# The expert layer's first norms and residual, placed in the last steps of the attention ahead of it

## The chip, the cores and the metric

The kernel runs on one core of a Trainium2 chip. The metric is the device time of one execution in microseconds, over all of its stages; the median of the runs counts. The core has five engines with a queue each: TensorE (PE, matmuls; its weight loads are shown as PEld), VectorE (DVE), ScalarE (ACT), GpSimd (POOL) and SyncE (SP, which issues the DMAs here). They run on their own and wait for each other by semaphores.

## The reference

A small vision transformer of four layers on x of 4 batches, 512 tokens and 256 channels: a token mixer and a sparse attention, an attention with sixteen heads and an expert layer behind it (layer 1), two layers more. The change lies in layer 1:

```python
h = h + _L1_attn_ref(_layernorm(h, axis=-1), L1_attn_wq, ..., L1_attn_gamma, L1_attn_beta, L1_attn_pe)
h = h + _L1_ffn_ref(_layernorm(h, axis=-1), L1_ffn_sim_matrix, L1_ffn_gates, L1_ffn_q_proj, ...)
...
    flat = hidden_states.reshape(b * t, c)
    logits = _normalize(flat, -1) @ _normalize(sim_matrix, 0) - jax.nn.sigmoid(gates)
    gated = jax.nn.relu(logits)
```

The attention's result, its own input with positions added included, is normalised over the channels and scaled by gamma and beta before it is added to h. h is then normalised again, turned, and multiplied with the normalised similarity matrix for the routing weights `rw` of 16 experts. The projections q, k and v of all experts are summed by `rw`, a causal attention of width 64 runs on the sums, and the output projection is weighted by `rw` again.

## The kernel before

The four batches are four blocks of 512 tokens; one block is 4 tiles (TPB = 4) of 128 tokens on the partitions, with 256 channels each, so a block of h or x is 128 x 1024. The program is a row of stages. Each stage is a block with one instruction list per engine, written out by hand, and a barrier stands between stages: no engine starts the next list before all have ended the one ahead. Within a list the order is the order of the code, and a wait holds everything behind it on that engine. `Chain.link` lets an engine wait for its own last write.

**attention** for layer 1 (names `a_...`) runs 16 steps (CORE_STEPS; 4 batches by 4 groups of 4 heads; step n is batch n // 4, group n % 4), each with 4 tiles `kt`. In a tile, TensorE makes scores of 128 keys by 512 queries (`columns`, L661), ScalarE takes their exponential (L1233), TensorE multiplies with the values (L682). Beside it, 6 tiles ahead (LEAD), TensorE makes scores by rows (L644) and VectorE takes their maxima (L966). The column scores take turns in three PSUM banks and the row scores in two pairs of banks, so a matmul waits for the exponential three before it and a row pair for the maxima two before it. ScalarE copies the maxima's row (L1171), GpSimd spreads it over the heads (L1283, `spread_rows`), and TensorE waits for that at the start of each step. `back_to_tokens` (L984, L986) brings the heads of the last step back, and `output` (L914) adds the output projection to `a_x`, for batch 3 at the very end. `add_bias` (L1297) is GpSimd's. At step 12 SyncE issues the loads of the expert layer's weights (`more.load`, 6 DMAs, the largest 3 MB). At its end GpSimd waits for them and broadcasts three rows to all partitions (`more.spread`, L1984: the gates, gamma, beta). Batch 0 of `a_x` is final since step 6, and the kernel doesn't touch batch 0 of h in the last steps.

**mixture** (names `m_r_...`) is the expert layer. VectorE's list begins with batch 0: statistics of `a_x` (L2342, L2345), the square of the similarity matrix (L2381), normalisation (L2351), gamma (L2362), beta (L2365), the sum into h (L2366), statistics of h, and the scaled copy `m_r_xsb`. ScalarE makes the deviations in between (L2248, L2256, L2258). TensorE sums the squares over the channels (L2200), turns the scaled copy (L1954), ScalarE copies it out (L2266), and TensorE makes the logits (L2105). GpSimd meanwhile clears retired semaphores and makes two constants, `lower` (L2072, L2075) and `selb` (L2071, L2080). Then VectorE routes (L2393 and around, some 27 small instructions) and gathers: 12 groups per batch, each a matmul pair (L2116) and on VectorE a product with `rw` (L2456) and a sum (L2463). For batches 1 to 3 the norms stand between the gathers of the batch before, and GpSimd adds beta and the residual.

Of the kernel before, what the change touches and what calls it, by code (L numbers as in the profile page):

```python
# [390 lines left out]
def attention(k, c, name, h, src, pre, w, out_mode, mask, x=None, ctx_out=None, more=None, load_here=False, then=None):  # L391
# [8 lines left out]
    last_rows = max(u for key, u in row.items() if key[0] == "max")  # L400
    scratch = nc.dram_tensor(f"{name}_scratch", [B, 3, 2, C, T], BF16, kind="Internal").ap()
# [18 lines left out]
    with stage(k, name, sems, bufs) as s:  # L420
# [370 lines left out]
        def _(dve):  # L791
# [330 lines left out]
        def _(act):  # L1122
# [130 lines left out]
        def _(pool):  # L1253
# [715 lines left out]
def mixture_weights(k, ctx, gamma, beta):  # L1969
# [10 lines left out]
    m.loads = 16 * 6  # L1980

    def spread():
        for buf in (m.gates, gamma, beta):
            nc.gpsimd.partition_broadcast(buf[:, :], buf[0:1, :], P).then_inc(m.rows, 1)  # L1984

# [33 lines left out]
def mixture(k, c, h, y1, gamma, beta, m, spin):  # L2019
# [6 lines left out]
            "rt", "rc", "at", "ac", "bc", "md", "y", "yd", "low", "sel", "simsq", "nps", "simsd", "simn"]  # L2026
    bufs = [("stt", TPB * 6, F32), ("mv", TPB * 2, F32), ("sdv", TPB, F32), ("rsv", TPB, F32),
            ("xsb", 2 * G4, F32), ("xfb", 2 * CT * T, F32), ("nn", TPB, F32),
# [6 lines left out]
            ("lower", E * E, F32), ("selb", EH, BF16), ("sqb", CT * E, F32), ("rn", E, F32)]  # L2035
    with stage(k, "m_r", sems, bufs) as s:
        xs, xf = ([t_[:, i * G4:(i + 1) * G4] for i in range(2)] for t_ in (s["xsb"], s["xfb"]))
# [14 lines left out]
        def _(pool):  # L2052
            clear_retired(k, pool)

            def residual(b):
                pool.wait_ge(s["g1"], b + 1)
# [33 lines left out]
        def _(pe):  # L2090
            def turn(b):
                pe.wait_ge(s["nd"], b + 1)
                if b:
# [104 lines left out]
            pe.wait_ge(s["simsq"], 1)  # L2198
            for i in range(CT):
                mm = nc.tensor.matmul(s.ps[:, 2, 0:E], c.ones[:, :], s["sqb"][:, i * E:(i + 1) * E], start=i == 0,  # L2200
# [44 lines left out]
        def _(act):  # L2245
            def first_deviation(b):
                act.wait_ge(s["var1"], b + 1)
# [1430 lines left out]
```

## Time and profile before

| | us |
|---|---|
| median of 3 runs | 2116.67 (2115.79 to 2121.64) |
| the profiled execution, its own time | 2117.82 |
| its span in the trace | 2115.7 |
| TensorE / VectorE / ScalarE / GpSimd busy | 1818.4 / 1449.8 / 859.9 / 268.6 |
| attention of layer 1, then the expert layer | from about 610 and from 924 |

A timeline row gives the start in us, the length, the engine, the line, the operation with what it writes and reads, the shape, and how many instructions are merged; in brackets stands the idle time of the engine before it and what ended it. A row of the windows view gives the stretch, its length, for PE, PEld, DVE, ACT and POOL the busy time with the number of instructions, then the granted clock of TensorE as a share of full speed (1.00 is 2.4 GHz, 0.50 is 1.2), the share of the DMA engines and GB/s. "issue" as a releaser means that the engine waited for nothing that the profile shows. Lengths of several merged instructions overlap a little with what follows.

### The profile page before, as it was taken

What the parts mean: (1) busy time and instruction counts of PE and PEld (TensorE: products, weight loads), DVE (VectorE), ACT (ScalarE), POOL (GpSimd) and SP (SyncE); (2) the same over time, 40 slices, a digit from 0 to 9 for tenths busy, and PEclk for the clock granted to TensorE, in tenths of its full rate; (3) what the DMA queues carried; (4) which work ended last, traced back from release to release, by engine and by line L of the source; (5) the groups of instructions that cost most, each with busy time, mean ns of one, the idle gap of its engine ahead of it and who ended that gap; (6) DMA issues with size and microseconds to landing.
All of it is one profiled execution on the core that took longest, in us unless ns stands there. A gap on an engine that the chain in (4) does not pass through costs nothing. (4 is left out here: it accounts for less than half of the span.)

```text
span 2115.7 us, 24507 instructions
## 1 busy us (share of the span) xinstructions
PE 1818.4 (86%) x8480; PEld 1007.8 (48%) x8548; DVE 1449.8 (69%) x2814; ACT 859.9 (41%) x1496; POOL 268.6 (13%) x349
## 2 busy tenths in 40 slices
PE   7779989795388999969999988989878998899797
PEld 6534545442262333334455565657634554444365
DVE  5377787546957777749876456679776665499724
ACT  1245445358616666641221113422245555522332
POOL 3001112100001111121010000000014445100200
PEclk9889999898698999979999999999979999999899
DMA  6143121000014221300000010000033232000000
GB/s 220 38 94 76 45 73 46 1 0 0 10 50 105 75 68 53 110 16 0 1 0 0 1 45 1 1 20 1 1 99 87 67 87 72 1 0 0 1 11 30
DMA packets 88861, 85.02 MB, mean 40 GB/s; under 512 B 13717, under 2 KB 83875, under 8 KB 88484
## 3 DMA queue, kind: packets, MB, share of 16 engines
q1 hardware_dynamic: 88740, 83.46, 14.1%
q8 instruction: 69, 1.13, 0.2%
q14 instruction: 52, 0.43, 0.1%
HBM read 62.44 MB, written 20.97 MB: 39 GB/s over the span
## 5 line engine op out<-in xcount | busy, mean ns | idle before, releaser
L1233 ACT ACTIVATE a_pt<-a_ps 128x512 f32<-128x512 f32 (+1 forms) x608 | 327.2, 579 | 267.2 <-PE a_ps L661 132.8
L966 DVE TENSOR_REDUCE a_nmf<-a_ps 128x2 f32<-128x1024 f32 (+2 forms) x224 | 253.7, 1145 | 82.8 <-PE a_ps L644 41.5
L644 PE MATMUL a_ps<-a_ks_,a_qs 96*128 96x512 bf16 (+3 forms) x768 | 254.0, 343 | 45.6 <-DVE a_nmf L966 12.0
L661 PE MATMUL a_ps<-a_qs,a_ks_ 128*128 128x512 bf16 (+3 forms) x711 | 228.3, 328 | 3.5 <-POOL a_qs L1283 1.9
L2116 PE MATMUL m_r_ps<-m_wq,m_r_xfb 128*128 128x512 f32 x384 | 174.8, 602 | 1.8 <-DVE m_r_prod L2456 1.8
L682 PE MATMUL a_ps<-a_pt,a_vsb 128*32 128x512 f32 (+3 forms) x1536 | 163.6, 498 | 7.2 <-POOL a_pt L1290 4.2
L661 PEld LDWEIGHTS a_ps<-a_qs,a_ks_ 128*128 128x128 bf16 x768 | 75.0, 98 | 178.5 <-ACT a_pt L1233 83.0
L1283 POOL COPY a_qs<-a_mrow 32x2048 bf16<-32x2048 bf16 x48 | 91.6, 1908 | 533.4 <-ACT a_mrow L1171 533.3
L956 DVE CUSTOM_DVE_ANT_0 a_ps<-a_ps,a_maskb 128x128 f32<-128x128 f32 (+3 forms) x256 | 118.8, 520 | 37.6 <-PE a_ps L644 28.8
L644 PEld LDWEIGHTS a_ps<-a_ks_,a_qs 96*128 96x128 bf16 x768 | 74.7, 99 | 120.7 <-DVE a_nmf L966 43.0
L3207 PE MATMUL i_s_ps<-i_s_xfb,i_wx 128*128 128x512 f32 x256 | 115.1, 592 | 0.0
L549 PE MATMUL a_ps<-a_xfb,a_wqk 128*128 128x512 f32 x192 | 99.8, 658 | 15.1 <-DVE a_wks L1047 5.8
L2116 PEld LDWEIGHTS m_r_ps<-m_wq,m_r_xfb 128*128 128x128 f32 x384 | 70.9, 192 | 81.1 <-issue 75.7
L1825 PE MATMUL f0d_ps<-f_down,f_U 128*128 128x256 f32 x192 | 46.1, 406 | 57.4 <-DVE f_U L1785 55.5
L2456 DVE TENSOR_TENSOR m_r_prod<-m_r_ps,m_r_rwb 128x1024 f32<-128x1024 f32 x48 | 58.6, 1220 | 47.8 <-PE m_r_ps L2116 47.0
L664 PE MATMUL a_ps<-a_maskt,identb 128*128 128x512 bf16 (+3 forms) x256 | 76.4, 301 | 6.6 <-POOL a_qs L1283 5.2
L852 DVE SCALAR_TENSOR_TENSOR a_rb<-a_ps,a_bqk,a_hib 128x512 f32<-128x512 f32 x48 | 35.8, 750 | 54.9 <-ACT a_hib L1149 43.3
L3207 PEld LDWEIGHTS i_s_ps<-i_s_xfb,i_wx 128*128 128x128 f32 x256 | 48.6, 190 | 50.5 <-issue 45.9
L1825 PEld LDWEIGHTS f0d_ps<-f_down,f_U 128*128 128x128 f32 x192 | 39.3, 206 | 64.7 <-DVE f_U L1785 56.3
L1290 POOL TENSOR_SCALAR_AFFINE_SELECT a_pt<-a_pt 128x256 f32<-128x256 f32 x128 | 53.0, 420 | 107.6 <-ACT a_pt L1233 107.2
L549 PEld LDWEIGHTS a_ps<-a_xfb,a_wqk 128*128 128x128 f32 x192 | 37.5, 209 | 59.4 <-issue 41.2
L3386 PE MATMUL i_f_ps<-i_w,i_f_hid 128*128 128x256 f32 x256 | 57.7, 387 | 2.7 <-DVE h L3514 2.7
(490 smaller groups left out, 3454.7 us busy)
## 6 DMA issues: line engine op xcount, KB each, us to landing
a_qs<-a_scratch SPq DMA_DIRECT2D x288, 64.0 KB, 2.9
a_ks_<-a_scratch SPq DMA_DIRECT2D x288, 64.0 KB, 3.0
a_scratch<-a_hib SPq DMA_DIRECT2D x48, 128.0 KB, 1.8
a_scratch<-a_midb SPq DMA_DIRECT2D x48, 128.0 KB, 1.8
a_scratch<-a_lob SPq DMA_DIRECT2D x48, 128.0 KB, 1.7
tok_x1b<-in_xT SPq DMA_DIRECT2D x2, 2048.0 KB, 9.8
m_wq<-in_m_wqkv SPq DMA_DIRECT2D x1, 3072.0 KB
tok_x0b<-in_xT SPq DMA_DIRECT2D x4, 512.0 KB, 7.5
```

What stands on the lines that cost most here:

```text
L549: mm = nc.tensor.matmul(s.ps[:, bank, :], w.wqk[:, i * 2 * C + m * P:i * 2 * C + (m + 1) * P], xf[:, i * T:(i + 1) * T], start=i == 0, sto ...
L644: mm = nc.tensor.matmul(s.ps[:, bank, o:o + W], qs[x.g][0:R, j * T + t * P:j * T + (t + 1) * P], ks[x.g][0:R, j * T:j * T + W], start=True ...
L661: mm = nc.tensor.matmul(s.ps[:, bank, o:o + W], ks[x.g][:, j * T + kt * P:j * T + (kt + 1) * P], qs[x.g][:, j * T + q0:(j + 1) * T], start ...
L664: mm = nc.tensor.matmul(s.ps[:, bank, o:o + W], c.identb[:, :], maskt[x.bp][:, kt * T + q0:(kt + 1) * T], start=False, stop=kt > 0)
L682: mm = nc.tensor.matmul(s.ps[32 * j:32 * j + 32, 7, q0:T], vs[x.par][:, (kt * GH + j) * 32:(kt * GH + j + 1) * 32], pt[kt % 2][:, j * T + ...
L956: one = nc.vector.tensor_tensor_reduce(scores, scores, m, 1.0, -3e38, ALU.add, ALU.max, nm[x.par][:, first + jj:first + jj + 1])
L966: nc.vector.tensor_reduce(nm[x.par][:, first:first + n_], scores, AX.X, ALU.max).then_inc(s["mx"], 1)
L1233: nc.scalar.activation(to, copy_rows(s.ps[:, bank, 0:heads * (T - q0)], T - q0), ACT.Exp).then_inc(s["ex"], 1)
L1283: nc.gpsimd.tensor_copy(copy_rows(qs[x.g][96:P, :], T), mrow[x.par][96:P, None, :].to_broadcast([32, GH, T])).then_inc(s["rp"], 1)
L1825: mm = nc.tensor.matmul(s.ps[:, t % 4, 0:C], ob[b % 2][:, i * T + j * P:i * T + (j + 1) * P], w.down[:, i * C:(i + 1) * C], start=i == 0, ...
L2116: mm = nc.tensor.matmul(s.ps[:, 4 + 2 * (n % 2) + u, :], xf[b % 2][:, i * T + j * P:i * T + (j + 1) * P], wq[:, i * 3 * EH + q * EH + u * ...
L3207: mm = nc.tensor.matmul(s.ps[:, 2 * b + m, :], wx[:, f * C + m * P:f * C + (m + 1) * P], xf[b][:, f * T:(f + 1) * T], start=m == 0 and f = ...
```

## The change

Eight pieces of batch 0's work leave the start of `mixture` and go into `attention`'s lists, as closures on the weights object (`m`), with their own semaphores and buffers:

- VectorE: `residual_statistics` (statistics of `a_x`, batch 0) at the end of step 12; `residual_norm` (normalisation, gamma, beta, sum into h, statistics of h, the square of the similarity matrix) at the end of step 14; `norm` (the scaled copy) after the last `back_to_tokens`, ahead of the last outputs.
- ScalarE: `first_deviation` in step 13 after tile 1, between two groups of exponentials, with a table load on either side; `deviation` (two roots) after the last sums, ahead of the last copy.
- GpSimd: the three broadcasts move from behind step 15 to the end of step 13, and GpSimd now waits for them.
- The lists of `mixture` lose these pieces. Their waits for batch 0 are gone, and those of batches 1 to 3 count one less.

```diff
@@ -1109,7 +1110,13 @@
                     if kt == 2 and before is not None:
                         back_to_tokens(before)
                     between_tiles(x_, kt)
+                    if fronted and n == CORE_STEPS - 4 and kt == TPB - 1:
+                        more.residual_statistics(dve, x)
+                    if fronted and n == CORE_STEPS - 2 and kt == TPB - 1:
+                        more.residual_norm(dve, h, x)
             back_to_tokens(Step(CORE_STEPS - 1))
+            if fronted:
+                more.norm(dve, h)
...
@@ -1241,7 +1248,11 @@
                     between_tiles(x_, kt)
                     if after is None and kt == 1:
                         att_copy(B - 1, 0)
+                    if fronted and n == CORE_STEPS - 3 and kt == 1:
+                        more.first_deviation(act, c)
             sums_out(Step(CORE_STEPS - 1))
+            if fronted:
+                more.deviation(act, c)
             att_copy(B - 1, 1)
...
@@ -1318,12 +1329,12 @@
-            if more is not None and more.spread is not None:
-                pool.wait_ge(s["pre"], 2 * B)
-                pool.wait_ge(s["rp"], CORE_STEPS)
-                pool.wait_ge(s["vs"], CORE_STEPS)
-                pool.wait_ge(more.loaded, more.loads)
-                more.spread()
+                if fronted and n == CORE_STEPS - 3:
+                    pool.wait_ge(s["rp"], n + 2)
+                    pool.wait_ge(s["vs"], n + 2)
+                    pool.wait_ge(more.loaded, more.loads)
+                    more.spread()
+                    pool.wait_ge(more.rows, 3)
...
+    def statistics(ch, src, ready):
+        for j in range(TPB):
+            last = nc.vector.bn_stats(m.stt[:, j * 6:j * 6 + 6], src[:, j * C:(j + 1) * C])
+        ch.link(last)
+        for j in range(TPB):
+            last = nc.vector.bn_aggr(m.mv[:, 2 * j:2 * j + 2], m.stt[:, j * 6:j * 6 + 6])
+        last.then_inc(ready, 1)
+
+    def scaled(ch, src, to):
+        ch.link(nc.vector.reciprocal(m.rsv[:, :], m.sdv[:, :]))
+        for j in range(TPB):
+            last = nc.vector.tensor_scalar(to[:, j * C:(j + 1) * C], src[:, j * C:(j + 1) * C],
+                                           m.mv[:, 2 * j:2 * j + 1], m.rsv[:, j:j + 1], ALU.subtract, ALU.mult)
+        return last
+
+    def residual_statistics(dve, y1):
+
+        m.chain = Chain(dve, m.dve)
+        statistics(m.chain, y1[:, 0:G4], m.var1)
+
+    def residual_norm(dve, h, y1):
+        ch = m.chain
+        dve.wait_ge(m.sd1, 1)
+        yv = copy_rows(y1[:, 0:G4], C)
+        ch.link(scaled(ch, y1[:, 0:G4], y1[:, 0:G4]))
+        dve.wait_ge(m.rows, 3)
+        ch.link(nc.vector.tensor_tensor(yv, yv, gamma[:, None, :].to_broadcast([P, TPB, C]), ALU.mult))
+        ch.link(nc.vector.tensor_tensor(yv, yv, beta[:, None, :].to_broadcast([P, TPB, C]), ALU.add))
+        ch.link(nc.vector.tensor_tensor(h[:, 0:G4], h[:, 0:G4], y1[:, 0:G4], ALU.add))
+        statistics(ch, h[:, 0:G4], m.var)
+        dve.wait_ge(m.loaded, m.loads)
+        nc.vector.tensor_tensor(m.sqb[:, :], m.sim[:, :], m.sim[:, :], ALU.mult).then_inc(m.simsq, 1)
+
+    def norm(dve, h):
+        dve.wait_ge(m.sd, 1)
+        scaled(m.chain, h[:, 0:G4], m.xsb[:, 0:G4]).then_inc(m.nd, 1)
+
+    def first_deviation(act, c):
+        act.wait_ge(m.var1, 1)
+        nc.scalar.activation(m.sdv[:, :], variance, ACT.Sqrt, bias=c.eps[:, 0:1]).then_inc(m.sd1, 1)
+
+    def deviation(act, c):
+        act.wait_ge(m.var, 1)
+        nc.scalar.activation(m.nn[:, :], variance, ACT.Sqrt, scale=float(C))
+        nc.scalar.activation(m.sdv[:, :], variance, ACT.Sqrt, bias=c.eps[:, 0:1]).then_inc(m.sd, 1)
...
             def turn(b):
-                pe.wait_ge(s["nd"], b + 1)
-                if b:
+                if b == 0:
+                    pe.wait_ge(m.nd, 1)
+                else:
+                    pe.wait_ge(s["nd"], b)
...
             ch.link(nc.vector.memset(s["rwparts"][:, :], 0.0))
-            residual_statistics(0)
-            similarity()
-            residual_norm(0)
             similarity_norm()
-            norm_statistics(0)
-            norm(0)
             for _ in route(0):
                 pass
```

VectorE, the last two steps of the attention. Before, the heads of steps 13, 14 and 15 come back with nothing between them, and behind the barrier (L75) the list of `mixture` starts with the norm:

```order
L984 RECIPROCAL a_rden<-a_ps 128x16
L986 TENSOR_TENSOR a_att<-a_ps,a_rden 128x4x64
L914 TENSOR_TENSOR a_x<-a_x,a_ps 128x512 x2
L75 UNCONDITIONAL_BRANCH
L2336 UNCONDITIONAL_BRANCH
L2502 MEMSET m_r_rwparts 128x128
L2342 BN_STATS m_r_stt<-a_x 128x6 x4
L2345 BN_AGGR m_r_mv<-m_r_stt 128x2 x4
L2381 TENSOR_TENSOR m_r_sqb<-m_sim 128x32
L2349 RECIPROCAL m_r_rsv<-m_r_sdv 128x4
L2351 TENSOR_SCALAR a_x<-a_x,m_r_mv,m_r_rsv 128x256 x4
L2362 TENSOR_TENSOR a_x<-a_x,a_gamma 128x1024
```

Now, between the heads of step 13 and those of step 14:

```order
L985 RECIPROCAL a_rden<-a_ps 128x16
L987 TENSOR_TENSOR a_att<-a_ps,a_rden 128x4x64
L2012 RECIPROCAL m_rsv<-m_sdv 128x4
L2014 TENSOR_SCALAR a_x<-a_x,m_mv,m_rsv 128x256 x4
L2029 TENSOR_TENSOR a_x<-a_x,a_gamma 128x1024
L2030 TENSOR_TENSOR a_x<-a_x,a_beta 128x1024
L2031 TENSOR_TENSOR h<-h,a_x 128x1024
L2005 BN_STATS m_stt<-h 128x6 x4
L2008 BN_AGGR m_mv<-m_stt 128x2 x4
L2034 TENSOR_TENSOR m_sqb<-m_sim 128x32
```

The whole norm and residual now stand ahead of the barrier. Around the barrier itself VectorE's list now reads:

```order
L2012 RECIPROCAL m_rsv<-m_sdv 128x4
L2014 TENSOR_SCALAR m_xsb<-h,m_mv,m_rsv 128x256 x4
L915 TENSOR_TENSOR a_x<-a_x,a_ps 128x512 x2
L75 UNCONDITIONAL_BRANCH
L2399 UNCONDITIONAL_BRANCH
L2556 MEMSET m_r_rwparts 128x128
L2440 TENSOR_SCALAR m_r_rn<-m_r_rn 128x16
```

The scaled copy comes ahead of the last two outputs, and the first work behind the barrier is that on the similarity matrix's norm (`m_r_rn`).

ScalarE in step 13 (`a_pt` are the exponentials, `a_osb` the sums of step 12, `a_mrow` the maxima's row for step 14). Before:

```order
L1233 ACTIVATE a_pt<-a_ps 128x512 x8
L1175 COPY a_osb<-a_ps 128x512
L1233 ACTIVATE a_pt<-a_ps 128x512 x8
L1171 CAST a_mrow<-a_ps 32x512
L1164 COPY a_afb<-a_ps 128x512
```

Now:

```order
L1182 COPY a_osb<-a_ps 128x512
L1240 ACTIVATE a_pt<-a_ps 128x512 x4
L2042 ACT_TABLE_LOAD
L2042 ACTIVATE m_sdv<-m_mv,eps 128x4
L1240 ACT_TABLE_LOAD
L1240 ACTIVATE a_pt<-a_ps 128x512 x4
L1178 CAST a_mrow<-a_ps 32x512
```

One root and two table loads stand in the middle of the eight exponentials of tiles 1 and 2. On GpSimd the code load (`ISA`) and the three broadcasts now stand ahead of the row spread for step 15, a code load more stands ahead of the last bias sums, and the one in `mixture` ahead of its first sum is gone.

## Rows read from the trace of the kernel before

**Rows 1.** Windows view: five stretches; columns as told above.
```profile
646.00:662.00 16.00, 13.48 (x31) 2.70 (x32) 14.67 (x15) 9.49 (x9) 2.28 (x2) 0.50 0.72 180
881.00:888.00 7.00, 6.71 (x43) 2.55 (x42) 5.60 (x8) 5.27 (x10) 2.20 (x2) 1.00 0.01 2
924.00:940.00 16.00, 1.04 (x5) 0.93 (x5) 14.76 (x35) 2.16 (x5) 6.09 (x6) 0.54 0.17 50
925.00:926.00 1.00, 0.00 (x0) 0.00 (x0) 0.96 (x7) 0.29 (x1) 0.00 (x0) 0.66 0.81 208
953.00:1000.00 47.00, 44.12 (x123) 20.39 (x122) 44.14 (x85) 4.59 (x8) 5.32 (x3) 1.00 0.00 0
```

**Rows 2.** Timeline of VectorE at the start of the expert layer.
```profile
926.70 3.31 DVE L2351 TENSOR_SCALAR a_x<-a_x,m_r_mv,m_r_rsv 128x256 f32<-128x256 f32 x4
930.05 2.18 DVE L2362 TENSOR_TENSOR a_x<-a_x,a_gamma 128x1024 f32<-128x1024 f32 x1
...
934.33 1.23 DVE L2366 TENSOR_TENSOR h<-h,a_x 128x1024 f32<-128x1024 f32 x1
...
936.07 1.40 DVE L2342 BATCH_NORM_STATS2 m_r_stt<-h 128x6 f32<-128x256 f32 x4
...
938.56 1.38 DVE L2351 TENSOR_SCALAR m_r_xsb<-h,m_r_mv,m_r_rsv 128x256 f32<-128x256 f32 x4
...
940.59 0.59 DVE L2412 TENSOR_REDUCE m_r_desc<-m_r_lower 128x16 f32<-128x256 f32 x1
...
946.34 0.23 DVE L2393 TENSOR_TENSOR m_r_lgb<-m_r_ps,m_r_sm 128x64 f32<-128x64 f32 x1 [1.67 <-PE m_r_ps L2105]
```

**Rows 3.** Timeline of TensorE in the same stretch: squares, turn, logits.
```profile
926.25 1.03 PE L2200 MATMUL m_r_ps<-m_r_sqb,ones 128*128 128x16 f32 x4 [3.25 <-DVE m_r_sqb L2381]
940.00 1.97 PE L1954 MATMUL m_r_ps<-ident,m_r_xsb 128*128 128x128 f32 x8 [12.71 <-DVE m_r_xsb L2351]
942.64 3.60 PE L2105 MATMUL m_r_ps<-m_sim,m_r_xfb 128*128 128x16 f32 x16 [0.68 <-ACT m_r_xfb L2266]
```

**Rows 4.** Timeline of ScalarE in the same stretch.
```profile
924.01 1.28 ACT L2248 ACT_TABLE_LOAD   x1 [3.05 <-PEq L75]
...
942.00 0.59 ACT L2266 COPY m_r_xfb<-m_r_ps 128x512 f32<-128x512 f32 x1 [0.27 <-PE m_r_ps L1954]
942.60 1.28 ACT L2311 ACT_TABLE_LOAD   x1
```

**Rows 5.** Timeline of GpSimd, end of the attention and start of the expert layer.
```profile
902.00 1.89 POOL L1283 COPY a_qs<-a_mrow 32x2048 bf16<-32x2048 bf16 x1 [13.91 <-ACT a_mrow L1171]
...
912.67 0.29 POOL L1984 PARTITION_BROADCAST m_gates<-m_gates  x1 [5.85 <-issue]
...
913.27 0.55 POOL L1984 PARTITION_BROADCAST a_beta<-a_beta  x1
...
928.19 0.52 POOL L2075 TENSOR_SCALAR_AFFINE_SELECT m_r_lower<-m_r_lower 128x256 f32<-128x256 f32 x1
928.67 4.55 POOL L2080 TENSOR_SCALAR_AFFINE_SELECT m_r_selb<-m_r_selb 128x1024 bf16<-128x1024 bf16 x3
```

**Rows 6.** Timeline of VectorE in the attention: step 12, and the end.
```profile
874.89 2.36 DVE L966 TENSOR_REDUCE a_nmf<-a_ps 128x2 f32<-128x1024 f32 x2 [0.68 <-PE a_ps L644]
...
912.10 0.26 DVE L984 RECIPROCAL a_rden<-a_ps 128x16 f32<-128x16 f32 x1 [9.80 <-PE a_ps L699]
...
922.24 1.49 DVE L914 TENSOR_TENSOR a_x<-a_x,a_ps 128x512 f32<-128x512 f32 x2 [2.61 <-PE a_ps L629]
```

**Rows 7.** Timeline of TensorE in steps 12 and 13.
```profile
878.16 0.38 PE L644 MATMUL a_ps<-a_ks_,a_qs 96*128 96x512 bf16 x1
...
883.99 0.39 PE L661 MATMUL a_ps<-a_qs,a_ks_ 128*128 128x512 bf16 x1
```

**Rows 8.** Timeline of ScalarE in step 13, and its last copy.
```profile
881.17 2.07 ACT L1233 ACTIVATE a_pt<-a_ps 128x512 f32<-128x512 f32 x4 [0.69 <-PE a_ps L661]
...
920.37 0.59 ACT L1164 COPY a_afb<-a_ps 128x512 f32<-128x512 f32 x1 [2.28 <-PE a_ps L617]
```

More of the change, by code:

```diff
@@ L400, in attention @@
     last_rows = max(u for key, u in row.items() if key[0] == "max")
+    fronted = more is not None and more.spread is not None
     scratch = nc.dram_tensor(f"{name}_scratch", [B, 3, 2, C, T], BF16, kind="Internal").ap()
@@ L1980, in mixture_weights @@
     m.loads = 16 * 6
+    m.stt, m.mv, m.sdv, m.rsv, m.nn, m.xsb, m.sqb = (
+        sb(n, cols) for n, cols in (("stt", TPB * 6), ("mv", TPB * 2), ("sdv", TPB), ("rsv", TPB), ("nn", TPB),
+                                    ("xsb", 2 * G4), ("sqb", CT * E)))
+    m.dve, m.var1, m.sd1, m.g1, m.var, m.sd, m.nd, m.simsq = (
+        nc.alloc_semaphore(f"m_front_{n}") for n in ("dve", "var1", "sd1", "g1", "var", "sd", "nd", "simsq"))
+    variance = m.mv[:, :].rearrange("p (t s) -> p t s", s=2)[:, :, 1]
     def spread():
@@ L1984, in spread @@
             nc.gpsimd.partition_broadcast(buf[:, :], buf[0:1, :], P).then_inc(m.rows, 1)
+    def statistics(ch, src, ready):
[36 more added lines that the diff above has]
+        nc.scalar.activation(m.sdv[:, :], variance, ACT.Sqrt, bias=c.eps[:, 0:1]).then_inc(m.sd, 1)
+    m.residual_statistics, m.residual_norm, m.norm = residual_statistics, residual_norm, norm
+    m.first_deviation, m.deviation = first_deviation, deviation
     def load(sp):
@@ L2025, in mixture @@
             "lg", "gtr", "exr", "rw", "pj", "pd", "red", "vd", "qk", "qf", "sc", "mx", "ex", "pt", "pc", "rwp",
[L2026 to L2028 removed]
+            "rt", "rc", "at", "ac", "bc", "md", "y", "yd", "low", "sel", "nps", "simsd", "simn"]
+    bufs = [("xfb", 2 * CT * T, F32),
             ("lgb", TPB * E, F32), ("gt", TPB * E, F32), ("pos", TPB * E, F32), ("ebuf", TPB * E, F32),
@@ L2034, in mixture @@
             ("rwparts", TPB * HD, BF16), ("rwt", T, BF16), ("atb", T, F32), ("mixt", 2 * EH // P * T, F32),
-            ("lower", E * E, F32), ("selb", EH, BF16), ("sqb", CT * E, F32), ("rn", E, F32)]
+            ("lower", E * E, F32), ("selb", EH, BF16), ("rn", E, F32)]
     with stage(k, "m_r", sems, bufs) as s:
-        xs, xf = ([t_[:, i * G4:(i + 1) * G4] for i in range(2)] for t_ in (s["xsb"], s["xfb"]))
+        xs, xf = ([t_[:, i * G4:(i + 1) * G4] for i in range(2)] for t_ in (m.xsb, s["xfb"]))
         prod = [s["prod"][:, i * EH:(i + 1) * EH] for i in range(2)]
@@ L2196, in output @@
                 mm.then_inc(s["y"], 1)
-            pe.wait_ge(s["simsq"], 1)
+            pe.wait_ge(m.simsq, 1)
             for i in range(CT):
-                mm = nc.tensor.matmul(s.ps[:, 2, 0:E], c.ones[:, :], s["sqb"][:, i * E:(i + 1) * E], start=i == 0,
+                mm = nc.tensor.matmul(s.ps[:, 2, 0:E], c.ones[:, :], m.sqb[:, i * E:(i + 1) * E], start=i == 0,
                                       stop=i == CT - 1)
@@ L2304, in attended_out @@
                 nc.scalar.copy(s["atb"][:, :], s.ps[:, 2, :]).then_inc(s["ac"], 1)
-            first_deviation(0)
             act.wait_ge(s["nps"], 1)
             nc.scalar.activation(s["rn"][:, :], s.ps[:, 2, 0:E], ACT.Sqrt).then_inc(s["simsd"], 1)
-            deviation(0)
             turned(0)
@@ L2376, in norm @@
                 scaled(h, b * G4, xs[b % 2], 0).then_inc(s["nd"], 1)
-                dve.wait_ge(s["nd"], b + 1)
-            def similarity():
-                dve.wait_ge(m.loaded, m.loads)
-                nc.vector.tensor_tensor(s["sqb"][:, :], sim[:, :], sim[:, :], ALU.mult).then_inc(s["simsq"], 1)
+                dve.wait_ge(s["nd"], b)
             def similarity_norm():
```

36 lines of the change are left out of this document (15 added, 21 removed).

## The prediction

> **What bounds the kernel now.** The stretch that the change touches is the seam between the attention of layer 1 and the expert layer. I looked first at the windows view around it [rows 1]: from 924 to 940 us TensorE is busy for 1.04 of 16 us, VectorE for 14.76, and the granted clock falls to 0.50 of full speed (1.2 GHz). No other engine has work for the matmuls there: this seam is bound by one chain on VectorE. In the next 47 us VectorE is busy for 44.14, so the whole first batch follows from the moment its first gather starts, and later batches follow from the first. The stages behind it are opened by barriers one after another, so time saved in the seam should reach the end of the program.
>
> Read [rows 2] as that chain: batch 0 of the attention's result is normalised (four subtractions and scalings, 3.31 us), gets its gamma (2.18) and beta, is added to h (1.23), then h's statistics (1.40 us, and about 0.4 for the aggregates) and its scaled copy (1.38). Only then TensorE turns it [rows 3], having stood idle for 12.71 us, ScalarE copies the turned chunks [rows 4], TensorE makes the logits, and routing starts at 946.34. The page's chain that ended last begins at 1978 us and says nothing of this place.
>
> **What the change removes from the path.** I time the new start of routing from what is left after the stage opens. It opens at 924.0, where ScalarE's first instruction stands [rows 4].
>
> - TensorE finds its squares of the similarity matrix ready and starts at about 924.1. Its four small matmuls took 1.03 us at the low clock [rows 3]; the turn follows at once, since the scaled copy is ready too. The clock was still full up to about 925.7 (0.66 over 925 to 926) [rows 1], 2.7 us after TensorE's last matmul, which ended 3.25 us before 926.25. So I take the small matmuls and the turn near full speed, about 0.6 and 1.1 us (the same eight transposes took 1.97 at the low clock), and the logits at the low clock, 3.60 us (half of that at the full one).
> - The copies end 2.6 us after the turn's start at the low clock [rows 3, 4], and I take 1.8 near full: 926.5. Logits then end at 930.1, and routing could start at 930.2.
> - Two other things must be there. GpSimd's `lower` is ready at 928.19 + 0.52 = 928.7 [rows 5], and behind it VectorE sums it (0.59) [rows 2] and makes three more steps of at most the size of the 0.23 us row: 930.1. The table load and the gates' exponential need 1.5 us behind the copies [rows 4]: 928.0. Both meet the logits or come earlier.
>
> So routing starts at 930.2 in place of 946.34: **16.1 us less**. If the clock stays low from the start (small matmuls 1.03, turn and copies 2.6, logits 3.60), it is 931.4, or 14.9 less. If it stays full, GpSimd's `lower` holds routing at 930.1, or 16.2 less.
>
> **What routing may lose.** Before, GpSimd's three selects on `selb` (to 933.2) [rows 5] ran beside the norm; now they run beside routing's first 3 us. The rows show that such overlap costs: four scalings took 3.31 us beside GpSimd and 1.38 without it, the gamma product 2.18 against 1.23 for a sum of the same size [rows 2]. I take 1.2 us, about what the gamma product lost and a little more; the ends are 0 and 2.3 (two remaining selects of about 1.15 us, each waited for in full).
>
> The Trainium skill, page "SBUF — State Buffer", section "SBUF: two separate sides", says that VectorE and GpSimd take their shared pair of ports as an exclusive lock for a whole instruction, and the other blocks. By that rule routing's first two-input step waits for each of two selects, 2.0 us in place of 1.2, and the forecast would be 0.8 us later; the trace's slow rows agree with it in kind.
>
> **What the attention pays.** Every moved instruction is placed in its new queue.
>
> 1. VectorE, end of step 12: four statistics and four aggregates, 1.8 us [rows 2], between the two maxima grouped at 874.89 [rows 6]. The second of them ends 1.8 us later, 879.1 and not 877.25, and it frees the bank that TensorE fills at 878.16 [rows 7]: TensorE is 1.0 us late, and everything in this steady state with it, less about 0.1 of an old wait that disappears. **Cost 0.9**, ends 0 (all slack) and 1.8 (none).
> 2. ScalarE, step 13 after the exponentials of tile 1: a table load, a deviation and a load back, 1.28 + 0.30 + 1.28 = 2.9 us. They fall inside the group of four exponentials that starts at 881.17, behind its first [rows 8]. Three banks take turns, so TensorE's matmul at 883.99 [rows 7] needs the group's second exponential, which now ends at 885.1 and not 882.3: TensorE is 1.1 us late. **Cost 1.1**, ends 0 and 2.9. Queued behind are ScalarE's mrow copy and through it GpSimd's spread of rows, both needed about 3 us later: hidden.
> 3. GpSimd, end of step 13: a code load and three broadcasts. The gap before the first broadcast is 5.85 us, the three take 1.2 [rows 5]. The weights they wait for are in (the DMA engines' share is 0.01 from 881 to 888) [rows 1], and GpSimd sits idle for 13.91 us before 902.00: hidden. A second code load now stands before the two bias sums of step 15; it starts at about 904.3, so load and sums have 18 us until they are needed at 922.24 [rows 6]: hidden. GpSimd's row spread at 902.00 is on TensorE's path; there VectorE's scalings now run beside it. The spread starts first, so I take 0, and 0.5 at most (a quarter of its 1.89).
> 4. VectorE, end of step 14: reciprocal, scalings (1.38, up to 3.31), three sums or products (1.23 each), statistics 1.8 and a small square: 7.3 to 9.3 us. The gap before 912.10 is 9.80 us [rows 6]. It fits, barely in the worst case. Even if late, the next need that moves the end is that of the last step's heads, whose product ends at 919.6 (2.61 before 922.24).
> 5. ScalarE at the end: a table load and two deviations, 1.28 + about 0.4 us, in a gap of 2.28 [rows 8]. VectorE's scaled copy, 0.2 + 1.38 us, in a gap of 2.61 before 922.24 [rows 6], starting when ScalarE is done at 919.8: it ends at 921.5. Both hidden with 0.6 us to spare, and nothing else of this stage ends later.
>
> **Sum.** -16.1 + 1.2 + 0.9 + 1.1 = -12.9 us. The profiled execution, 2117.8 us with a span of 2115.7, goes to 2104.9 and its span to 2102.8; it lies 1.1 us above the median, so the median of 2116.67 goes to **2103.8 us**.
>
> **The rivals.**
>
> - *Table switches cost twice what the rows show.* If each of the three added switches in the attention emptied the engine and held it for as long again as its 1.28 us row, step 13 would lose 2.6 us more and the end of the attention about 0.7, where 0.6 was to spare: 3.3 us, giving 2107.1. Against it, the load at 942.60 begins when the copy at 942.00 ends (0.59 us) [rows 4]. Chance 0.06. The Trainium skill, "ScalarE: Activation LUTs", section "What ACT_TABLE_LOAD costs", gives about 1.38 us of drain beside each load of about 1.28; by it the time would be some 3.7 us later.
> - *The stalls of steps 12 and 13 let TensorE's clock fall.* In the same attention the clock stood at 0.50 from 646 to 662 us, though TensorE was busy for 13.5 of those 16 us [rows 1]. Work at that level takes twice as long. A stretch of 17 us would give back 8.5 us: 2112.3. From 25.8 us on the whole gain is gone, and if it stayed low from 882 to the attention's end (some 38 us of work, doubled), the kernel would be **slower, about 2142**. It speaks against it that the two stalls are of about 1 us each, and that after TensorE's last matmul of the attention the clock held at full for 2.7 us of idle time [rows 1, 3]. Chance 0.05 for a stretch that leaves less than 6 us of gain, 0.03 for slower.
> - *The norm in step 14 misses its gap.* If `rows` comes late, or sharing with GpSimd stretches all of it, VectorE is late with the last transposed heads. It must be some 6 us late, up to those last heads, to move the end at all; then each us counts. Up to 6 us of loss: 2110. Chance 0.04.
> - *More than forecast.* If the stalls are absorbed in full and GpSimd's selects cost nothing: 2116.67 - 16.2 = 2100.5. Chance 0.12 with its surroundings.
>
> **How the numbers follow.** The forecast, with the unknown costs about the middle of their ends, has 0.70. Its own ends are 2100.5 (gain 16.2, no cost) and 14.9 - 2.3 - 4.7 - 0.5 = 7.4 of gain, 2109.3. The range takes these with 1 us beside them for the spread of the medians: 2099.5 to 2110. It holds the first rival, most of the last two, and leaves out the fallen clock. A measurement of this kernel can tell about 0.3% (6.4 us) from no change. Faster by more: 0.70 + 0.12 + 0.06 + 0.02 of the third rival = 0.90; within: 0.07; slower: 0.03.
>
> **What would show it.** In the new trace: routing's first step 6 to 7.5 us after the stage opens (22.3 before); TensorE's turn within 1.5 us of the opening; the last TensorE wait on maxima in step 12 of about 1 us and one on an exponential of about 1 us in step 13, and the stage opening 2 us later than 924.0. GpSimd's broadcasts should end before 897 and no engine should wait for them. The forecast is wrong if the stage opens more than 5 us late, if VectorE's first gather doesn't move by what routing moved, or if TensorE's granted clock is below 1.00 between 880 and 922.

## The result and the profile after

| | before | after |
|---|---|---|
| median of 7 runs each, us | 2121.64 (2115.79 to 2124.02) | 2110.57 (2105.18 to 2114.36) |
| ratio, 95% interval | | 0.9948, 0.9933 to 0.9963 |
| the profiled execution / its span | 2117.82 / 2115.7 | 2112.34 / 2110.2 |

The change gains 11.1 us where 12.9 was forecast; by the interval, the gain is 7.9 to 14.2 us. The predicted time of 2103.8 is missed by 6.8 us all the same, and 2110.57 lies just above the range, which ended at 2110. Of the 6.8 us, 5.0 are the level: the median of the kernel before stood at 2121.64 in these seven runs, not at the 2116.67 of the three that the forecast started from. The other 1.8 us are gain that did not come. The two profiled executions differ by only 5.5 us, so the traces have to tell what belongs to the change and what to the execution.

**What the attention pays.** GpSimd's row spread of step 12, the last landmark ahead of anything that changed, starts at 858.26 us (858.06 before), so all that follows is compared with an offset of 0.20 us. VectorE's timeline at the end of step 12 (columns as in [rows 2]), then TensorE's first row score behind it:

```profile
875.10 1.22 DVE L967 TENSOR_REDUCE a_nmf<-a_ps 128x2 f32<-128x1024 f32 x1 [0.68 <-PE a_ps L645]
876.24 1.39 DVE L2005 BATCH_NORM_STATS2 m_stt<-a_x 128x6 f32<-128x256 f32 x4
877.67 0.38 DVE L2008 BATCH_NORM_AGGREGATE m_mv<-m_stt 128x2 f32<-128x6 f32 x4
877.97 2.32 DVE L967 TENSOR_REDUCE a_nmf<-a_ps 128x2 f32<-128x1024 f32 x2
```

```profile
879.22 0.39 PE L645 MATMUL a_ps<-a_ks_,a_qs 96*128 96x512 bf16 x1 [0.69 <-DVE a_nmf L967]
...
886.27 0.39 PE L662 MATMUL a_ps<-a_qs,a_ks_ 128*128 128x512 bf16 x1 [1.29 <-ACT a_pt L1240]
```

The matmul that stood at 878.16 before [rows 7] stands at 879.22: less the offset, 0.86 us late. The one that stood at 883.99 stands at 886.27, 2.08 us late, so step 13 added 1.22. It waits for ScalarE, whose timeline shows why:

```profile
882.09 0.60 ACT L1240 ACTIVATE a_pt<-a_ps 128x512 f32<-128x512 f32 x1 [1.15 <-PE a_ps L662]
882.71 1.28 ACT L2042 ACT_TABLE_LOAD   x1
884.00 0.30 ACT L2042 ACTIVATE m_sdv<-m_mv,eps 128x4 f32<-128x4 f32 x1
884.32 1.28 ACT L1240 ACT_TABLE_LOAD   x1
885.61 0.60 ACT L1240 ACTIVATE a_pt<-a_ps 128x512 f32<-128x512 f32 x1
```

Each row starts within 0.02 us of the end of the one above: no drain stands beside the loads. GpSimd's timeline has the moved broadcasts in idle time (the last ends at 897.8, not before 897 as the prediction's sign had it, and GpSimd then idles for 6.57 us), and the row spread of step 15 at 904.33 (902.00 before [rows 5], so 2.13 late):

```profile
896.62 0.29 POOL L2001 PARTITION_BROADCAST m_gates<-m_gates  x1 [5.86 <-issue]
...
904.33 1.89 POOL L1294 COPY a_qs<-a_mrow 32x2048 bf16<-32x2048 bf16 x1 [6.57 <-ACT a_mrow L1178]
```

**The norm in step 14, and the last outputs.** VectorE's timeline from the scalings to the next heads:

```profile
904.85 2.62 DVE L2014 TENSOR_SCALAR a_x<-a_x,m_mv,m_rsv 128x256 f32<-128x256 f32 x4
907.51 1.23 DVE L2029 TENSOR_TENSOR a_x<-a_x,a_gamma 128x1024 f32<-128x1024 f32 x1
...
913.02 0.16 DVE L2034 TENSOR_TENSOR m_sqb<-m_sim 128x32 f32<-128x32 f32 x1
914.36 0.26 DVE L985 RECIPROCAL a_rden<-a_ps 128x16 f32<-128x16 f32 x1 [1.18 <-PE a_ps L700]
```

The norm fits, with 1.18 us of idle left. Its scalings took 2.62 us, not 1.38, beside the row spread that ends at 906.22. Near the end of the stage the next view (windows; columns as told ahead of the trace rows) and TensorE's last outputs hold the first thing that was not forecast:

```profile
922.00:924.00 2.00, 1.31 (x6) 0.98 (x7) 1.56 (x5) 0.72 (x2) 0.00 (x0) 0.78 0.02 4
924.00:926.00 2.00, 2.00 (x6) 1.62 (x5) 0.54 (x1) 0.00 (x0) 0.00 (x0) 0.50 0.00 0
926.00:928.00 2.00, 0.95 (x4) 0.43 (x2) 0.84 (x3) 0.00 (x0) 0.00 (x0) 0.87 0.00 0
```

```profile
923.35 3.54 PE L630 MATMUL a_ps<-a_wo,a_afb 128*128 128x256 f32 x8 [0.68 <-ACT a_afb L1171]
927.94 0.59 PE L2266 MATMUL m_r_ps<-m_sqb,ones 128*128 128x16 f32 x4 [1.05 <-PEq L75]
928.38 1.07 PE L1965 MATMUL m_r_ps<-ident,m_xsb 128*128 128x128 f32 x8
930.17 3.59 PE L2171 MATMUL m_r_ps<-m_sim,m_r_xfb 128*128 128x16 f32 x16 [0.73 <-ACT m_r_xfb L2331]
```

The granted clock was at its lower level (0.50, 1.2 GHz) during nearly all of the last eight output matmuls; they took 3.54 us (1.99 where it stood at 1.00, in the experiments below). At 922 us, just ahead, it still stood at 1.00, and TensorE's last wait before the eight was the 0.68 us of the row. Behind the barrier, squares and turn ran at the full clock and the logits at the lower one, as forecast.

**The seam.** VectorE's timeline: the sum of `lower`, the first steps of the routing, the first gather.

```profile
932.56 0.58 DVE L2466 TENSOR_REDUCE m_r_desc<-m_r_lower 128x16 f32<-128x256 f32 x1 [2.53 <-POOL m_r_lower L2139]
933.18 0.43 DVE L2468 TENSOR_SCALAR m_r_desc<-m_r_desc 128x16 f32<-128x16 f32 x1
...
934.14 0.23 DVE L2447 TENSOR_TENSOR m_r_lgb<-m_r_ps,m_r_sm 128x64 f32<-128x64 f32 x1
934.40 0.54 DVE L2447 TENSOR_TENSOR m_r_lgb<-m_r_lgb,m_gates 128x64 f32<-128x64 f32 x1
...
935.45 0.78 DVE L2477 TENSOR_TENSOR m_r_gt<-m_r_gt,m_r_top 128x64 f32<-128x64 f32 x1
...
941.96 1.22 DVE L2510 TENSOR_TENSOR m_r_prod<-m_r_ps,m_r_rwb 128x1024 f32<-128x1024 f32 x1
```

Routing starts 6.15 us after the opening, which is taken here and below at VectorE's first clearing behind the barrier (927.99; 924.11 before). From there to the first gather it takes 7.82 us where it took 6.94 (953.28 less 946.34 [rows 2]). The loss of 0.88 lies in steps with two inputs, at 934.40 and 935.45 (0.54 and 0.78 us, against 0.23 and 0.22 before), beside GpSimd's selects (the three on `selb` run from 932.42 to 936.17). The first routing step, at 934.14, reads one operand from PSUM and kept its 0.23 us.

### The profile page after: what moved, and what is told of

It reads as the page before. It is cut to its first block and busy times, and to the rows that moved or that the text cites. A ratio compares the mean times of both kernels' runs of the same rounds, so it can differ in the third digit from the quotient of the medians.

```text
span 2110.2 us, 24509 instructions
## 1 busy us (share of the span) xinstructions
PE 1822.4 (86%) x8480; PEld 1008.3 (48%) x8548; DVE 1449.2 (69%) x2814; ACT 862.1 (41%) x1498; POOL 266.2 (13%) x349
```

## The experiments

Each row of the table below is one trace. e2, e3, e4 and e8 were run only once, so they are read by their traces and not by their times. Two theories stood after the first pair of traces. **A**: the local terms are right, and where TensorE stands at half clock differs by chance from execution to execution. **B**: the change itself brings half-clock work. Landmarks were read from each run's own trace: the row spread of step 12 (before anything changed), that of step 15, the opening of the expert layer (VectorE's first clearing), its first gather, its 25th (some 106 us later) and its 48th. In the table each is taken from the run's own step 12, less the same of the kernel before; minus is earlier.

| run | step 12 starts at | step 15 | opening | first gather | 25th | 48th |
|---|---|---|---|---|---|---|
| e0_before_again | 858.96 | 0.00 | 0.00 | 0.01 | 0.02 | 0.02 |
| changed, first profile | 858.26 | 2.13 | 3.68 | -11.52 | -9.63 | -9.63 |
| e1_after_again | 858.01 | 2.12 | 2.12 | -13.08 | -11.19 | -11.19 |
| e13_after_third | 857.72 | 2.12 | 2.12 | -13.07 | -11.18 | -11.19 |
| e12_after_delayed | 859.34 | 2.12 | 2.12 | -11.23 | -11.24 | -11.25 |
| e11_before_delayed | 859.23 | 0.00 | 0.00 | 1.87 | 3.52 | 3.52 |
| e3_deviation_later | 855.35 | 1.16 | 1.16 | -14.05 | -13.84 | -13.84 |
| e4_statistics_spread | 860.23 | 1.41 | 2.82 | -12.41 | -10.71 | -10.72 |
| e5_constants_early | 863.37 | 2.12 | 2.11 | -14.45 | -14.26 | -14.27 |
| e6_all_three | 860.90 | 0.44 | 1.80 | -15.11 | -13.47 | -13.47 |
| e14_two_edits | 859.97 | 1.16 | 2.65 | -13.69 | -13.49 | -13.50 |
| e2_tables_twice | 860.66 | 7.68 | 9.36 | -5.84 | -3.95 | -3.95 |
| e8_norm_behind | 858.54 | 2.13 | 3.62 | -8.04 | -6.35 | -6.35 |

### Both kernels once more

> The kernel before, once more. It sizes the noise of the comparison and gives a second record of its granted clock. Theory A (where TensorE stands at half clock differs by chance from execution to execution): the ratio to the kernel before is 1.000 within 0.002, and its profile has half-clock stretches in other places than the first profile, with landmarks behind 1000 us shifted by up to some us. Theory B (half-clock stretches belong to a program): the two profiles of before agree within 1 us everywhere, and the gain of 5.5 us at the end of the first pair of profiles is the true one.

> The changed kernel, once more. Theory A (clock by chance): gain against before 11 to 13 us (ratio 0.9940 to 0.9948), the first gather of the expert layer is 10.5 to 13 us earlier than before, and the fall of the clock in the last outputs of the attention (0.50 at 923.4 us, which made eight matmuls 3.54 us long instead of 1.99) is there in some profiles and not in others. Theory B (the change causes it): the last outputs are at half clock again, the first gather is 11.3 us earlier, and the gain at the end is nearer to 5.5 us than to 12.

Before against itself: 2119.85 us (11 runs) against 2119.52, ratio 1.0002 (0.9991 to 1.0013). The changed kernel: 2108.15 us (6 runs), ratio 0.9951 (0.9935 to 0.9967), a gain of 11.4. The two profiles of before agree within 0.03 us at all landmarks, and those of e1_after_again and e13_after_third within 0.01, so small differences between landmarks can be read. The changed kernel's last outputs are at full clock this time:

```profile
923.08 1.99 PE L630 MATMUL a_ps<-a_wo,a_afb 128*128 128x256 f32 x8 [0.68 <-ACT a_afb L1171]
```

So the opening comes 2.12 us late (2.0 forecast), and the first gather 13.08 us early. The changed kernel doesn't always have the fall in the last outputs: one of its three profiles does. Six of the eleven profiles of this kernel and its variants have it (the first one, e2, e4, e6, e8, e14), and none of the three of before and of before delayed; whether the change makes it likelier stays open. But theory A does not hold as a whole: between the first and the 25th gather the changed kernel loses 1.89 us, the same in all three of its profiles, and before does not. 1.7 of the 1.9 are a half-clock stretch on eight projections for batch 1. The other 0.2 falls between the 9th and the 10th gather (4.13 us apart instead of 3.93, in e1 and in e14), and stays in the variants that lack the stretch (e3, e5, e14); its cause is not known. TensorE's timeline at that place, of e1_after_again and then of the kernel before:

```profile
992.52 5.35 PE L2182 MATMUL m_r_ps<-m_wq,m_r_xfb 128*128 128x512 f32 x8
```

```profile
1005.46 3.65 PE L2116 MATMUL m_r_ps<-m_wq,m_r_xfb 128*128 128x512 f32 x8
```

### Is it the moved work, or the place in time?

Both kernels were run with a useless clearing on VectorE between batch 0's routing and its first gather:

```diff
             for _ in route(0):
                 pass
+            ch.link(nc.vector.memset(s["prod"][:, 0:1664], 0.0))
```

> The kernel before with VectorE clearing 1664 columns of scratch (0.9 to 1.8 us) between batch 0's routing and its first gather. In five of six profiles that shift the gather, the changed kernel and its variants had a half-clock stretch some 53 us behind the first gather, which costs 1.7 us, and two profiles of before had none. Theory C (the stretch comes where the same gaps of TensorE fall at another point in time, and a shift alone brings or removes it): with the shift of 1 to 2 us the stretch is there, and the kernel is slower by the clearing plus up to 1.7 us: 0.9 to 3.5 us slower. Rival D (the stretch belongs to the moved work): no stretch, slower by the clearing alone, 0.9 to 1.8 us.

> The changed kernel with the same clearing at the same place. Theory C: the half-clock stretch at 53 us behind the first gather is gone, from 60 us behind it on the program runs no later than the changed kernel itself (0 us, give or take 0.9), although 0.9 to 1.8 us were added. Rival D: the stretch is still there and everything is 0.9 to 1.8 us later.

> The changed kernel a third time, beside its variants of this call. Gain against before 11 us, give or take 2; by landmarks, first gather 13.1 us earlier (11.5 if the last outputs of the attention fall into a half-clock stretch), and the half-clock stretch 53 us behind the first gather is there again if it goes with this kernel, and not if it comes by chance (before showed none in two profiles).

(Counted over all profiles so far, the stretch was in six of the eight of the changed kernel and its variants, missing in e3 and e5. Later e13 had it, and e12 and e14 did not.) The clearing took 1.45 us and moved the first gather by 1.86. Before then has the stretch, and the changed kernel loses it. The same eight matmuls, in e11_before_delayed and in e12_after_delayed:

```profile
1008.51 5.30 PE L2116 MATMUL m_r_ps<-m_wq,m_r_xfb 128*128 128x512 f32 x8
```

```profile
995.50 3.65 PE L2182 MATMUL m_r_ps<-m_wq,m_r_xfb 128*128 128x512 f32 x8
```

And the windows view over the stretch's place, of e11_before_delayed and of e12_after_delayed:

```profile
1001.00:1017.00 16.00, 13.87 (x36) 6.18 (x37) 13.28 (x24) 4.00 (x10) 5.31 (x3) 0.89 0.01 1
```

```profile
987.00:1003.00 16.00, 13.54 (x39) 5.87 (x38) 14.24 (x25) 4.50 (x11) 5.31 (x3) 1.00 0.00 1
```

By the landmarks, the clearing costs before 1.87 + 1.65 = 3.52 us, and costs the changed kernel nothing: its 25th gather stands at -11.24 with it and at -11.19 without. The medians go the same way: 2126.98 us for before with the clearing (ratio 1.0035, 1.0024 to 1.0047), 2106.02 for the changed kernel with it (0.9937, 0.9925 to 0.9949) and 2107.89 without (0.9947, 0.9935 to 0.9958). The intervals of the changed kernel with and without the clearing overlap, so for it no difference is shown in either direction. Before loses more in the medians (6.8 us) than at the landmarks; that other stretches behind the expert layer moved too is likely, and not shown: the profiled execution, 2123.42 us, was the fastest of its six. Theory C holds at this place: the gaps of TensorE ahead of the eight matmuls are the same in both kernels (1.42 us), and delaying the work, with nothing moved between the stages, brings the stretch or takes it away. So the moved work is not needed for it; in the changed kernel the shift that this work gives is left as its cause. Each delayed kernel has one profile, though, and the clearing doesn't only shift: it also makes TensorE wait longer at the first gather (2.67 us instead of 0.83 in the changed kernel). Nor does every shift matter: the first profile of the changed kernel runs 1.56 us later behind the opening than e1_after_again, and both have the stretch. And the size of the shift at the first gather doesn't tell: the stretch is there at -13.08 and -15.11 and missing at -13.69 and -14.45. By which rule a shift brings it stays open.

### The table switches

```diff
         nc.scalar.activation(m.sdv[:, :], variance, ACT.Sqrt, bias=c.eps[:, 0:1]).then_inc(m.sd1, 1)
+        nc.scalar.activation(m.warm[:, 0:1], c.eps[:, 0:1], ACT.Exp)
+        nc.scalar.activation(m.warm[:, 1:2], c.eps[:, 0:1], ACT.Sqrt)
```

> In step 13 one exponential and one root of a single element are added behind the deviation, so two more table loads stand between the exponentials (four instead of two). Theory (a switch costs its row of 1.28 us and the stall is the sum less what three banks cover): TensorE's wait in step 13 grows from 1.29 to 3.9 to 4.4 us. Rival (each switch has a drain as long again that the rows hide): it grows by 5 us or more. If slack took it, it would stay under 2.

TensorE's timeline, then the windows around it:

```profile
891.66 0.61 PE L662 MATMUL a_ps<-a_qs,a_ks_ 128*128 128x512 bf16 x1 [4.29 <-ACT a_pt L1240]
```

```profile
888.00:890.00 2.00, 0.00 (x0) 0.00 (x0) 0.00 (x0) 1.97 (x4) 0.00 (x0) 1.00 0.00 0
890.00:892.00 2.00, 0.34 (x1) 0.13 (x2) 0.00 (x0) 1.99 (x4) 0.00 (x0) 0.59 0.00 0
892.00:894.00 2.00, 2.00 (x10) 1.18 (x9) 1.23 (x1) 1.66 (x4) 0.02 (x1) 0.50 0.03 8
```

The wait grew from 1.29 to 4.29, by 3.00 us: two loads of 1.28 and two activations of 0.20, 2.96 us together, so nothing near a second length of each load stands beside them. Here a switch costs its row. During the wait the clock fell, and the work behind it ran at half speed until about 897 us (the granted clock is 0.52 over 890.6 to 897.4, and 1.00 from 899 on). Step 15 stands at 7.68, which is 5.56 more than in the changed kernel and so 2.56 more than the wait: about half of those 5.5 us of work at half clock. The prediction's rival of a stall that lets the clock fall is real, at a wait of 4.29 us; at 1.29 us no profile of the changed kernel shows it.

### Where in the attention the pieces stand

```diff
-                    if fronted and n == CORE_STEPS - 3 and kt == 1:
+                    if fronted and n == CORE_STEPS - 3 and kt == TPB - 1:
                         more.first_deviation(act, c)
```

> The deviation of step 13 and its two table loads stand behind the last tile's exponentials, just ahead of the copy of the maxima's row. Theory (ScalarE has a gap of some 1.6 us there, and the next exponential is needed later): TensorE's wait is 0 to 0.7 us in place of 1.15, and the stage opens 0.5 to 1.2 us earlier. Rival: the copy of the row is now 2.9 us late, GpSimd's spread and with it the next step start late, and TensorE loses 1 to 2 us at the start of step 14.

TensorE's timeline has no wait for an exponential left in step 13, and step 15 comes 0.96 us earlier than in the changed kernel (1.16 against 2.12): of step 13's cost 0.3 is left. The single execution took 2099.54 us, but its step 12 already started 2.9 us earlier than in the first profile of the changed kernel, with the same code up to there; that part is not the edit.

```diff
-                    if fronted and n == CORE_STEPS - 4 and kt == TPB - 1:
-                        more.residual_statistics(dve, x)
+                    if fronted and n == CORE_STEPS - 4:
+                        more.residual_statistics(dve, x, kt)
```

> One of the four statistics (0.35 us) behind each tile of step 12 and the aggregates behind the last, instead of all eight instructions behind the last tile. Theory (VectorE is idle 0.68 us at a time between maxima, so pieces of 0.35 us hide): the loss of 0.93 us in step 12 shrinks to 0 to 0.4 us. Rival (VectorE is the bound over the whole step): the loss stays 0.9 us, only spread over the tiles.

Step 15 stands at 1.41, 0.71 less: 0.15 is left of step 12's 0.86. VectorE has room between the maxima of a step, but not at one point for 1.8 us at once.

### The seam

In e5_constants_early, `lower` and `selb` are allocated with the weights and made by a closure that GpSimd runs behind the broadcasts in step 13; the same instructions leave `mixture`.

```diff
                     pool.wait_ge(more.rows, 3)
+                    more.constants(pool)
```

> GpSimd's two constants (lower and selb) are made at the end of step 13 of the attention, behind the three broadcasts, instead of at the start of the expert layer. Theory L (routing's small steps lose 0.9 us because GpSimd's selects hold VectorE, and the wait of 2.53 us for lower stands in front of them): the route from its first step to the first gather takes 6.9 us instead of 7.8, and its first step waits for the logits, so the first gather comes 0.9 to 1.5 us earlier. Rival: the route is slow for another reason (half clock of the small matmuls in it), and it still takes 7.8 us. In the attention the 8 us of GpSimd's work must fit before the row spread of step 15 at 904.3 us (idle from 897.8); if it does not fit, about 1.5 us of TensorE's time is lost there and the sum is zero or worse.

The route takes 6.94 us again, and now its first step waits for the logits:

```profile
937.20 0.23 DVE L2454 TENSOR_TENSOR m_r_lgb<-m_r_ps,m_r_sm 128x64 f32<-128x64 f32 x1 [1.44 <-PE m_r_ps L2178]
937.46 0.23 DVE L2454 TENSOR_TENSOR m_r_lgb<-m_r_lgb,m_gates 128x64 f32<-128x64 f32 x1
```

That is 0.88 us from the contention and 0.48 from the start (5.67 instead of 6.15 after the opening), 1.37 at the first gather. About 0.2 of the 0.48 is the clock and not the constants: the logits took 3.38 us here and 3.59 in the changed kernel. Its 25th gather is at -14.26: it has no stretch at half clock; that its other shift is the reason is likely, and not shown. Median 2105.82 us, ratio 0.9936 (0.9925 to 0.9948).

In e8_norm_behind only `more.norm` and `more.deviation` go back from the attention's lists to the start of those of `mixture`.

> Only the scaled copy and the two deviations go back behind the barrier; the residual and the statistics stay in the attention. Theory (behind the barrier they are on the path, ahead of it they are hidden): a table load 1.28, two deviations 0.3, reciprocal and scalings 1.7 stand before the turn, so the turn starts 3 to 4 us later after the stage opens, and the first gather 2 to 3.5 us later than in the changed kernel. It also takes VectorE's and ScalarE's work away from ahead of the last outputs: if that work had caused the clock's fall there (923.4 us), the last eight output matmuls are back at 2.0 us; if not, 3.5 us may be seen again.

VectorE's and TensorE's timeline behind the opening at 928.1, and TensorE's last outputs ahead of it:

```profile
930.11 2.25 DVE L2010 TENSOR_SCALAR m_xsb<-h,m_mv,m_rsv 128x256 f32<-128x256 f32 x4
```

```profile
923.62 3.48 PE L630 MATMUL a_ps<-a_wo,a_afb 128*128 128x256 f32 x8 [0.68 <-ACT a_afb L1169]
...
932.42 1.97 PE L1961 MATMUL m_r_ps<-ident,m_xsb 128*128 128x128 f32 x8 [3.68 <-DVE m_xsb L2010]
```

The turn starts 4.3 us behind the opening instead of 0.5, and the first gather is 3.5 us later than in the first profile of the changed kernel. The last outputs are at half clock here too, with neither the scaled copy nor the roots ahead of them: the fall doesn't need these.

### Together

> Three edits together: the constants early, the deviation of step 13 behind its last tile's exponentials instead of behind tile 1, and one of the four statistics behind each tile of step 12 instead of all four behind the last. Theory (local terms add): 0.9 us back in step 12, 0.6 to 1.2 in step 13, 0.9 to 1.5 in the routing: 2.4 to 3.6 us less than the changed kernel, ratio to the kernel before 0.993. Rival (the places with slack take them up or the clock decides): within 1 us of the changed kernel.

> The constants early and the deviation of step 13 behind the last tile's exponentials; the statistics of step 12 stay where they are. By the landmarks of the single edits, the first gather comes 14.1 + 1.4 = 15.4 us earlier than before (against 13.1 for the changed kernel). Theory (local gains reach the end): 2.3 us less than the changed kernel, ratio to before 0.9935 to 0.994. Rival (what the clock does later decides): anywhere within 2 us of the changed kernel.

The local gains add: step 15 at 0.44 in e6_all_three is 1.68 less than the changed kernel, where the single edits give 0.96 + 0.71. Its first gather, at -15.11, is the earliest of all, although its last outputs fell into half clock (the opening loses 1.4 us). In e14_two_edits they did too, and its first gather came 13.69 us early where 15.4 was expected; the opening lost 1.49 of the missing 1.7. The medians don't follow: 2111.34 us for e6_all_three (ratio 0.9956, 0.9944 to 0.9968), 2108.21 for e14_two_edits (0.9943, 0.9930 to 0.9955). No variant is shown to be faster than the changed kernel; e5_constants_early has the lowest ratio, and its interval overlaps. So the expectation that the local gains reach the end (a ratio of 0.993 for e6_all_three) was missed. What a variant gains in the seam, 1 to 2 us, is no larger than one half-clock stretch, 1.4 to 1.7 us.

## Why the prediction was right or wrong

Against the profiles in which the last outputs ran at full clock (e1_after_again, e13_after_third):

| term | forecast | measured |
|---|---|---|
| step 12, statistics | +0.9 | +0.86 |
| step 13, two table loads and a root | +1.1 | +1.22 |
| broadcasts, reload, step 14, scaled copy | 0 | 0 |
| routing starts after the opening | 6.2 | 6.15 (22.23 before) |
| the seam's own gain | -16.1 | -16.1 |
| routing, beside the selects | +1.2 | +0.88 |
| first gather | -12.9 | -13.08 |
| behind it, in the expert layer | 0 | +1.9 |

- **What bounds it, and the moved chain**: right. The 16.1 us are 22.23 less 6.15, and the routing waited for `lower` and the steps behind it as much as for the logits, both within 0.4 us of each other, as the working had it.
- **The attention's costs**: right in mechanism and size. e3_deviation_later and e4_statistics_spread show that both were a matter of the point chosen: 0.96 of 1.22 and 0.71 of 0.86 go away.
- **The norm in step 14**: right; it needed 8.5 us of its gap. **The scaled copy** ended at 923.8, and the outputs did not wait for it.
- **Contention in the routing**: the mechanism was right, the size 0.3 too large. e5_constants_early takes exactly the 0.88 away. By the exclusive lock of the Trainium skill ("SBUF — State Buffer", "SBUF: two separate sides"), the prediction worked out 2.0 us, two selects each waited for in full. The trace agrees in kind: two steps with both inputs in SBUF were held. But the second and the third select (933.72 to 934.87 and 935.01 to 936.17) were partly over when these steps came up, so each waited only for the rest, 0.31 and 0.56 us.
- **Rival, table switches at twice the price**: wrong. e2_tables_twice measured 3.00 us for two switches with their activations, whose rows sum to 2.96. (By the prediction's own terms, three drains of 1.38 less the 0.6 to spare are 3.5 us and not 3.7.) The drain of about 1.38 us beside each load, from the Trainium skill's "ScalarE: Activation LUTs", "What ACT_TABLE_LOAD costs", is not seen in either kernel.
- **Rival, the clock falls because of the stalls**: not in the changed kernel, where the clock stood at 1.00 from step 12 to 922 us; shown to exist at a wait of 4.29 us. One reading behind it was off: over 925 to 926 us before, a share of 0.66 between the levels 1.00 and 0.50 means full clock for a third of that microsecond, so the clock fell at about 925.3 and had held for 2.3 us of idle time, not 2.7. The small matmuls and the turn started 1.05 us after the last output matmul, and ran at full clock all the same.
- **The step that failed, for the gain**: "time saved in the seam should reach the end of the program". It put at nothing whatever the shift does behind the first gather. Eight matmuls of batch 1 fell into a half-clock stretch, 5.35 us instead of 3.65, and with 0.2 more 1.9 of the 13.1 us were gone at the 25th gather. What is left, 11.2, is near the gains of the medians (11.1, 11.4 and 12.3 us), but the single traces lose more behind it: taken from step 12, they end 5.7, 10.2 and 10.0 us before that of the kernel before.
- **The step that failed, for the time**: the level and the range. The sum was set on the median of three runs, 2116.67, and allowed 1 us for their spread. Before's median was 2121.64, 2119.52 and 2120.21 in the three comparisons, single runs reach from 2115.79 to 2126.42, and those of the changed kernel from 2104.33 to 2115.52. The median of three was low by luck, by some 3 to 5 us. The miss of the range by 0.57 us is in part luck too: the changed kernel's other two medians, 2108.15 and 2107.89, lie inside it. Two to three us more on either side belonged to the range, whatever the change.
- **The warning sign named**, "the granted clock below 1.00 between 880 and 922", was set too narrow: the fall came at about 923, in the first profile, and cost 1.56 us. Without that fall the opening was 2.12 us late, as forecast.

Open: which half-clock stretches behind the expert layer go with a shift and which come by chance. Between the 48th gather and the end the difference to before shrank by 3.9 us in the first pair of profiles, by 1.0 with e1_after_again and by 1.2 with e13_after_third; that this is half-clock work is likely by these runs, and not shown.

## What to carry to other kernels

Work moved from behind a barrier into idle time ahead of it is priced well, term by term, from rows of the trace; put each piece where its engine has a gap of its size, or cut it up to fit, since the place decides how much of its length is paid (here 0.86 us or, spread over the tiles, 0.15 for 1.8 us of statistics). But a shift of a compute-bound stretch behind it is not neutral: where TensorE has short gaps, the same matmuls can land at full or half clock, and at the 25th gather a delay of 1.86 us had cost one kernel 3.5 us and the other nothing. So compare landmarks against a common point ahead of the change before believing a difference at the end, and give the range the spread of the level as well as that of the terms.

## What was not expected of the hardware

- The granted clock depended on when a piece of work ran and not only on what it was: the eight matmuls of batch 1 took 3.65, 5.35, 3.65 and 5.30 us in before, changed, changed and delayed, before and delayed. In all three profiles of the changed kernel it was 5.35. The longest wait of TensorE in the 20 us ahead of them was 1.42 us.
- Two executions of one program agreed to 0.03 us from step 12 to the 48th gather, 331 us later. Where step 12 started differed by 0.9 us between the two of before, and lay between 855.35 and 863.37 us in all fourteen profiles, variants included, with the same instructions ahead of it.
- A VectorE step with two inputs is held by a GpSimd select even when it has only four columns: in e8_norm_behind such a product took 1.11 us beside the first select on `selb`, and 0.15 in the changed kernel, where it ran ahead of the selects.

```profile
932.88 1.11 DVE L2444 TENSOR_TENSOR m_r_sm<-m_nn,m_rsv 128x4 f32<-128x4 f32 x1
```
